# Setup products spread over the first batch's steps, and other step orders for the first and last rounds

**Profiler page.** One profiled execution on the slowest core, in us unless ns is written; L12 is line 12 of the kernel. 1 busy time (PEld: TensorE's weight loads), 2 busy tenths in 40 slices (PEclk: granted clock), 3 DMA queues, 4 the chain that ended last, 5 costly groups with the idle time before them and its releaser, 6 DMA issues. The chain is left out here.

```text
span 2027.6 us, 37522 instructions
## 1 busy us (share of the span) xinstructions
PE 1876.7 (93%) x13657; PEld 1437.7 (71%) x13657; DVE 1341.1 (66%) x3466; ACT 958.4 (47%) x1926; POOL 607.8 (30%) x490
## 2 busy tenths in 40 slices
PE   5699999999999999999999999998987559999998
PEld 4466677676777767777776777776665349999997
DVE  2456576767767676776767677677764566676664
ACT  1244465556556555655655565554442233333332
POOL 0112031212213121221312123031312046777674
PEclk8689899999999999999999999998988769999999
DMA  6232344424244442425344242432120254444231
GB/s 194 83 94 96 122 137 136 140 95 162 84 157 136 138 139 94 162 91 157 128 138 145 88 162 96 137 116 95 61 79 11 73 183 121 95 89 87 43 46 23
DMA packets 205703, 224.85 MB, mean 111 GB/s; under 512 B 15083, under 2 KB 195248, under 8 KB 205520
## 3 DMA queue, kind: packets, MB, share of 16 engines
q1 hardware_dynamic: 191136, 206.40, 31.4%
q0 software_dynamic: 14384, 16.06, 4.9%
HBM read 150.82 MB, written 72.52 MB: 110 GB/s over the span
## 5 line engine op out<-in xcount | busy, mean ns | idle before, releaser
L1262 DVE TENSOR_REDUCE MX<-bank 128x2 f32<-128x512 f32 x768 | 493.3, 684 | 211.4 <-PE bank L898 210.1
L1511 ACT ACTIVATE PT<-bank 128x512 f32<-128x512 f32 x768 | 417.0, 597 | 208.4 <-PE bank L935 203.9
L898 PE MATMUL bank<-KS,QS 32*128 32x256 f32 (+1 forms) x1536 | 193.3, 330 | 32.2 <-DVE MX L1262 22.3
L950 PE MATMUL bank<-PT,VA 128*32 128x256 f32 x3072 | 212.0, 395 | 2.3 <-ACT PT L1511 1.2
L935 PE MATMUL bank<-QM,KS 32*128 32x256 f32 (+1 forms) x1536 | 198.5, 337 | 8.6 <-ACT PT L1511 5.2
L1864 ACT ACTIVATE hid<-bank,b1T 128x512 f32<-128x512 f32 x128 | 87.8, 686 | 226.8 <-PE bank L1816 226.8
L898 PEld LDWEIGHTS bank<-KS,QS 32*128 32x128 f32 (+1 forms) x1536 | 121.3, 193 | 96.9 <-DVE MX L1262 48.3
L935 PEld LDWEIGHTS bank<-QM,KS 32*128 32x128 f32 (+1 forms) x1536 | 118.9, 191 | 93.1 <-issue 45.3
L743 POOL TENSOR_TENSOR rrA<-uwA,cst 128x4 f32<-128x4 f32 x16 | 16.3, 1021 | 431.7 <-DVE uwA L1231 431.7
L1829 PE MATMUL bank<-W2h,hTh 128*128 128x256 f32 x512 | 142.9, 279 | 0.0
L1829 PE MATMUL bank<-W2l,hTh 128*128 128x256 f32 x512 | 141.5, 276 | 0.0
(11 more groups left out here) (332 smaller groups left out, 3756.7 us busy)
## 6 DMA issues: line engine op xcount, KB each, us to landing
W<-in_L_ffn_w_dram SPq DMA_DIRECT2D x48, 1024.0 KB, 7.5
KS<-k_dram SPq DMA_DIRECT2D x64, 512.0 KB, 4.9
QS<-q_dram SPq DMA_DIRECT2D x64, 512.0 KB, 5.9
k_dram<-qTQ SPq DMA_DIRECT2D x32, 256.0 KB, 2.5
q_dram<-pTQ SPq DMA_DIRECT2D x32, 256.0 KB, 2.6
k_dram<-PRP SPq DMA_DIRECT2D x32, 256.0 KB, 2.5
q_dram<-cTP SPq DMA_DIRECT2D x32, 256.0 KB, 2.6
X<-in_x_dram SPq DMA_DIRECT2D x16, 256.0 KB, 2.7
```

The source lines that it names most:

```text
L898: x = mm(halves(u)[:, r, :], Q[strip, slot, r * P:(r + 1) * P], K[strip, slot, :], start=True, stop=True)
L950: x = mm(bank[4][SLOT * j:SLOT * (j + 1), 0:D], V[:, kc, n * per:n * per + SLOT], PT[:, n % 8, kc, :], start=kc == 0, stop=kc == 1, tile_p ...
L1262: v.tensor_reduce(MX[:, slot % 4, j, :], halves(u), AX, ALU.max, negate=True).then_inc(h.maxed, 1)
L1511: s_.activation(PT[:, n % 8, :, :], halves(2 + n % 2), ACT.Exp, scale=h.scale).then_inc(h.exp, 1)
```

**Timings so far.**

| | before |
|---|---|
| median of 3 runs | 2028.9 us |
| profiled execution, its own time | 2029.42 us |
| profiled execution, span | 2027.6 us |
| PE busy | 1876.7 us (93%) |
| VectorE busy | 1341.1 us (66%) |
| ScalarE busy | 958.4 us (47%) |
| mean granted TensorE clock | 0.952 |
| PE busy tenths, 40 slices | `5699999999999999999999999998987559999998` |
| PE clock tenths, 40 slices | `8689899999999999999999999999988769999999` |

**Task.**

```python
x = x + _L0_xattn_ref(ctx, ctx, _layernorm(x), Wk, Wv, bv, Wq, bq, Wo, bo)
x = x + _L0_ffn_ref(_layernorm(x), ...)      # 32 heads, then the batch's expert
x = x + _L1_xattn_ref(_layernorm(x), ctx, Wq, bq, Wk, bk, Wv, bv)
x = x + _L1_ffn_ref(_layernorm(x), ...)      # 16 heads, top-2 of 8 experts
# in _L0_xattn_ref
kp, vp, qp = k @ Wk.T, v @ Wv.T + bv, q @ Wq.T + bq
probs = softmax(qp @ kp.T / sqrt(256))
return (probs @ vp) @ Wo.T + bo
# in _L1_xattn_ref
q, k_ext = h @ Wq + bq, ext @ Wk + bk
scores = concatenate([q . (h @ Wk + bk), q @ k_ext.T])
```

**Change tried.** The loads that the setup needs are put into three groups with a semaphore each (layer A's query and key matrices; the output and value matrices; those of the second cross attention), the small vectors have their own and half of them are issued by ScalarE. The setup's transposes and products are cut into six functions and called from the steps of the first batch in the Q thread; temporary tiles are those of the P thread. VectorE's copies of the results are placed in the same steps. The wait for the remaining weights moves from before the first step to where they are first read. `busy(n)` issues n products of 128 columns into bank 4 whose result nothing reads. FIRST is another text of the same length, 373 letters, the repeats of ORDER fall from 12 to 11, and FOURTH is another text of 612 letters, where before it had 497.

```diff
@@ schedule @@
-    for order in (FIRST, SECOND, THIRD, *[ORDER] * (n - 4), FOURTH, EARLY, LATE, LAST):
+    for order in (FIRST, SECOND, THIRD, *[ORDER] * (n - 5), FOURTH, EARLY, LATE, LAST):
@@ loads @@
-        loads = [(raw[n], rows(...)) for n in raw]
-        loads += [(vecs[2 * i:2 * i + 2, :], ...) for i, n in enumerate(COLS)]
-        loads += [(b1rows[...], ...)]
-        loads.append((rowA[:, 0, :], a["L0_xattn_bo"].partition_broadcast(P)))
+        loads_A = raw_of("WqA", "WkA")
+        loads_B = raw_of("WoA", "WvA") + [(rowA[:, 0, :], a["L0_xattn_bo"].partition_broadcast(P))]
+        loads_C = raw_of("WqC", "WkC")
+        loads_C += [(b1rows[r * NE * FC:(r + 1) * NE * FC, :], ...) for r in range(B // NE)]
+        SET = {n: i + 1 for i, n in enumerate("cols MA qk WoT WA rowA WqT WkT b1T MC qkC bqbk u".split())}
@@ sync @@
-            for dst, src in loads:
-                sp.dma_start(dst, src).then_inc(s_load, 16)
+            for some, landed in ((loads_A, s_rawA), (loads_B, s_rawB), (loads_C, s_rawC)):
+                for dst, src in some:
+                    sp.dma_start(dst, src).then_inc(landed, 16)
+                if some is loads_A:
+                    for dst, src in col_loads[:6]:
+                        sp.dma_start(dst, src).then_inc(s_cols, 16)
@@ tensor, before the rounds @@
-            t.wait_ge(s_load, NLOAD)
...
-            t.transpose(bank[0][:, 0:NV], vecs, ident[0:NV, 0:NV])
-            t.transpose(bank[1][:, 0:P], b1rows, ident).then_inc(s_setpe, 1)
-            turn(2, raw["WoA"]).then_inc(s_setpe, 1)
-            turn(3, raw["WqC"]).then_inc(s_setpe, 1)
-            turn(4, raw["WkC"]).then_inc(s_setpe, 1)
-            product(5, raw["WqA"], raw["WkA"]).then_inc(s_setpe, 1)
...
-            t.wait_ge(s_set, NSET)
-            t.wait_ge(s_rest, NREST)
+            def busy(n):
+                for _ in range(n):
+                    mm(bank[4][:, 0:P], ident, cst[:, C_TRI:C_TRI + P], start=True, stop=True)
+            def set_first():
+                t.wait_ge(s_cols, 16 * len(col_loads))
+                t.transpose(bank[0][:, 0:NV], vecs, ident[0:NV, 0:NV]).then_inc(s_setpe, 1)
+                t.wait_ge(s_rawA, 16 * len(loads_A))
+                product(6, raw["WqA"], raw["WkA"]).then_inc(s_setpe, 1)
+            def set_bias():
+                t.wait_ge(s_set, SET["cols"])
+                # 4 products of one column: WkA with the query bias
...
+            def set_turn():
+                t.wait_ge(s_rawB, 16 * len(loads_B))
+                turn(2, raw["WoA"]).then_inc(s_setpe, 1)
+            def set_values():
+                t.wait_ge(s_set, SET["WoT"])
+                product(7, raw["WvA"], WoT).then_inc(s_setpe, 1)
+                # 4 products of 256 columns: the value bias with WoT
...
+            def set_second():
+                t.wait_ge(s_rawC, 16 * len(loads_C))
+                turn(2, raw["WqC"]).then_inc(s_setpe, 1)
+                t.wait_ge(s_set, SET["rowA"])
+                turn(3, raw["WkC"]).then_inc(s_setpe, 1)
+            def set_rest():
+                t.wait_ge(s_set, SET["qk"])
+                t.transpose(bank[1][:, 0:P], b1rows, ident).then_inc(s_setpe, 1)
+                t.wait_ge(s_set, SET["WkT"])
+                product(6, WqT, WkT).then_inc(s_setpe, 1)
+                # the second cross attention's bias products
...
@@ tensor, lin1: what follows each step of the first batch (all under "if first(b)") @@
+                        busy(8)             # before turn(5, CXA)
+                        set_first()         # after it
+                        set_bias()          # after turn(5, NQ)
+                        busy(4)
+                        t.wait_ge(s_set, SET["MA"])   # before product(5, MA, nTQ)
+                        set_turn()          # after it
+                        busy(3)
+                        set_values()        # after product(5, qTQ, cxTQ)
+                        set_second()        # after turn(5, PRQ)
+                        busy(4)             # after product(5, CXA, pTQ)
+                        t.wait_ge(s_set, SET["WA"])   # before product(5, cTQ, WA)
+                        busy(18)            # after it
+                        busy(4)             # layer B: after turn(5, NQ)
+                        t.wait_ge(s_rest, NREST)      # before product(5, wB["wk"], zTQ)
+                        busy(5)             # after it
+                        busy(5)             # after product(5, wB["wq"], zTQ)
+                        set_rest()          # after product(5, zTQ, wB["wv"])
+                        busy(14)
@@ tensor, scores @@
+                    if n == 0 and first(b):
+                        t.wait_ge(s_set, NSET)
@@ vector @@
-            def setup():
...
+            def set_copy(name, dst, src):
+                v.wait_ge(s_setpe, SET[name])
+                v.tensor_copy(dst, src).then_inc(s_set, 1)
...
+                        set_copy("cols", cols[:, :], bank[0][:, 0:NV])
+                        set_copy("MA", MA[:, :, :], halves(6))
+                        set_copy("qk", qkbias[:, 0:2], bank[1][:, 0:2])
...
@@ scalar @@
-            s_.wait_ge(s_set, NSET)
+            for dst, src in col_loads[6:]:
+                s_.dma_start(dst, src).then_inc(s_cols, 16)
...
+            s_.wait_ge(s_const, 16)
+            s_.activation(stC[:, 16:17], cst[:, 0:1], ACT.Copy).then_inc(s_warm, 1)
```

More of the change, by code:

```diff
@@ L121 @@
 N_R = 1 + N_ROUTE * 2
-FIRST = "STESEQSESQSPSQPTESPQQSSSPPVEEESSPQPQEPETPSSTQEPEVVVQPSSSSTPQEVSSEVPPSVQEPPPPQQPTSVQESQSSSPESEQPPPTVEPSPEETQPEQQPTQVESPSPSVEEVPPEPQPEPVEPETEQQSSPETVTPSEPSPQSSETPVSVEPQSESEVSEPTSESQPESPVESVEPSPTQESVQEPQQSEQSPSQQQQETQPSTPVSEQPEVEPQSEPPTSEPTQPVSPVPEPPESTQPSQPEVSPQEPSPSVPVSTVEPPSPEPEPQSPSPESPSQTEPPQSVPSEPTESPEVSPEQQQQSQPEQQVPEPSEPEQVQPTEQVESEPSEVSETSEVSEQVETPPESQPTESPSVPSEPTS"
+FIRST = "PSSVPQETPTEPSPSSPPSQSSSSSPSQSSQEQVESSVSSSVSQVPEEVSEPPTPPPVVSPTVPPPQPTTSSQQESPQVEPPQVPQVQTEPTSTEQESSPQSQSVPESSQQQPEETEQSTEQSPPPEEEPEEPEPPEPQEEPESQVSTEEPPSPTPSEPEPEPPQPSVEPSESPPPPTQEVSQSEVESQEVSEVQEQPSPQQQQPQPQTSEVPSEQPSESTPSPTSSEVEQESVTEVESSQVQPPQPTESTVPSEQPSVPVSPPEEPPPTEEPVPESEPEQESPQPSEVQSPPQETSPQPQEQQSPSQEQVPEVSPQSEPTPPESVESPQQVSEQETSEPSEVSETQEVSEVSEPPTSQPESTPESVPESPTS"
 SECOND = ""
 THIRD = ""
-FOURTH = "PPPQQPQSEVSPQTESQPPQEVSPQSPVSEQSPEQSETPSEPQVQESPQESTPQEVQPEVQVQEPSPQSEPPQSEPEQTEPVRRPREVRRQSERVSESTQSVESPPETPERRRQSPQTQESPVSERVSEPRRSPRTSPRSRPPSTPESRSEVSEQQPRTQPEVSEQPVSQPSEQPSQESPQEPSQEVSPQRRERRVRPRRRTQPEVEQRRPRRESPRVPRTPEPERERRVSERRPVRESRPVSTPPEQQSPEQRQTPESVRPSRQRREPTQQSPRRRPPESRPSPSTRPEVQRSSEPEVTSVVEEQPQQPSSQPQSQESPPQTPEQSPESSQVTESQQSEVQRERRPQERPRPRERREPRRRPRRVTSEQRERRSVVPQSPVEEESSPTPQSPESPETSPETPPVSEVPSEVPEPSPTSQSEQQTQTPVSQEEVPSEPPPVSEVSPPEEPSQQVVPVQSVSEPEQVEETPQPTSVEPEEPEEESQQQSESSPQPQQS"
+FOURTH = "PPQPPPPQSPQEVSPQSEPQSPTSEVSEQPPTQSEVPQPSEQPESVEQVEPSQPEQPVSETQPESQPESVSEPVETQESQPESVESTQEVSEVSEPTPQPVESPQQTPESQPPQSPSVESQPTPQPPPQSPEQESVEPTQPSVEQSPQESPSQEVSPQPTEQSPQVSQPEQPSQESPTQSEPPESQVSERREVETRPESRRVESPQQQRQQEVSEVERTRSVERPPSEPTSPESVRRPERSTPPTESPSVESPQRRPSEVSPSRPTESRSQEPESQVEQPVQTPSQPRQSEPPQSVQEPQRSRERRRPSETPEVERRQPPRERRRRVRQPSEPVRESPRQTERSVERRSREVSTEQPSPREVETQPRPEVPRPESRRRPRRVSRPQPQTSQRPQPRSEQPRPTQEPREPPEVEQVEQTSSPQPQQPEPQPVQPQVVSSRSRRSPEVERERVEQTEEESPPSRSSERRPRSPRVRQEQETRVESSSEERRRRPSTSVSPSSPTSESPPPETSEVSQETSPPSEVEPPPPPPTEPPPVSPQESPVQQPQQPQQQSPQPTEEQPPTEQVVSPESESESESSVSVSESESEVEEVQETPSEEVSPVTQPQQQQQQE"
 EARLY = ""
@@ L495, in col @@
             return cols[:, i:i + 1]
-        s_const, s_load, s_rest, s_cst, s_setpe, s_set = (sem(n) for n in ("s_const", "s_load", "s_rest", "s_cst", "s_setpe", "s_set"))
+        s_const, s_rest, s_cst, s_setpe, s_set = (sem(n) for n in ("s_const", "s_rest", "s_cst", "s_setpe", "s_set"))
+        s_cols, s_rawA, s_rawB, s_rawC, s_warm = (sem(n) for n in ("s_cols", "s_rawA", "s_rawB", "s_rawC", "s_warm"))
         s_x, s_cxA, s_cxC, s_w, s_store = (sem(n) for n in ("s_x", "s_cxA", "s_cxC", "s_w", "s_store"))
@@ L557, in layers @@
         rows = lambda n: a[n].rearrange("(c p) d -> p c d", p=P)
-        loads = [(raw[n], rows(f"L0_xattn_{n[:2]}" if n[2] == "A" else f"L1_xattn_{n[:2]}")) for n in raw]
-        loads += [(vecs[2 * i:2 * i + 2, :], a[n].rearrange("(c p) -> c p", p=P)) for i, n in enumerate(COLS)]
-        loads += [(b1rows[r * NE * FC:(r + 1) * NE * FC, :], a["L0_ffn_b1"].rearrange("e (f p) -> (e f) p", p=P)) for r in range(B // NE)]
-        loads.append((rowA[:, 0, :], a["L0_xattn_bo"].partition_broadcast(P)))
+        raw_of = lambda *names: [(raw[n], rows(f"L0_xattn_{n[:2]}" if n[2] == "A" else f"L1_xattn_{n[:2]}")) for n in names]
+        col_loads = [(vecs[2 * i:2 * i + 2, :], a[n].rearrange("(c p) -> c p", p=P)) for i, n in enumerate(COLS)]
+        loads_A = raw_of("WqA", "WkA")
+        loads_B = raw_of("WoA", "WvA") + [(rowA[:, 0, :], a["L0_xattn_bo"].partition_broadcast(P))]
+        loads_C = raw_of("WqC", "WkC")
```

(114 more changed lines are left out.)

**After the run.** Run time went down by 1.4%.

| | before | after |
|---|---|---|
| median of 4 runs | 2029.15 us | 2003.68 us (2000.94 to 2015.08) |
| ratio, 95% interval | | 0.9864 (0.9830 to 0.9898) |
| profiled execution, its own time | 2029.42 us | 2001.66 us |
| its span | 2027.6 us | 1999.9 us |
| PE busy | 1876.7 us | 1879.9 us |

The kernel became faster by 25.5 us. PE (TensorE) does more, not less: 130 more matmuls and 3.2 us more busy time, so all of the gain is idle time that went. In the two profiled executions the span is 27.7 us shorter, and PE's idle time fell by 30.9 us, from 150.9 (2027.6 - 1876.7) to 120.0 us (1999.9 - 1879.9).

The account below looks back on a forecast made before the run. PE was taken as over nine tenths busy from about 100 us, so time saved before the first scores shifts everything behind. Terms 18 - 3 + 4 + 5 = 24 us less gave 2005 us, range 1988 to 2022.

Parts of the forecast that it names:

- The earlier start: Start of the kernel: needed loads land near 10 us, first batch's product with MA near 17 us instead of 34.86, minus 18.
- Setup products inside the chain delay it: First batch's chain: the other setup products sit between its steps, partly fill its waits and delay it by plus 3 us.
- The products that nothing reads: At 70 to 80 us: they lift a granted clock of 0.62, only partly on the chain, minus 4 us; own time in waits.
- The last rounds: End, 1550 to 1600 us, PE busy 29.75 of 50 us: another order starts the last batch's chain earlier, minus 5 us.
- another order can only start it earlier: Last batch's own chain (norm 4.7 us, routing tables 9.2 us): no order removes it, an earlier start gives minus 5 us.
- The strongest way to be slower: New texts make engines wait on each other: 15 us given back, 20 added, some 2034 us; slower by over 1%: 0.04.

**Why the prediction was right, and where it was not.**

**What made the kernel faster is that the first batch no longer stands behind the whole setup, neither behind all its loads nor behind all its products.** Before, TensorE waited 14.95 us for the last of the setup loads, ran 14.6 us of setup products, and only then began the first batch. With the loads in groups and the products spread over the first batch's steps, and with the old step orders and no fillers (the products that nothing reads), the kernel took 2012.7 us against 2031.05 us before (ratio 0.9902, 0.9873 to 0.9931): 18.3 of the 25.5 us. With a wait for all loads put at the start of the same kernel it took 2031.02 us (ratio 0.9997), and in the full change that wait cost 17 us (2020.63 against 2003.68 us), with first scores 18.7 us later.

How the 18.3 us divide between the two parts is not shown. The wait that was put back includes the remaining weights, which the kernel before awaited only behind its setup products, when they had long landed (near 24.7 us, with TensorE busy until 29.59 us). So it starts TensorE at 23.42 us instead of 14.95, and this hides what the spreading wins: from the first product to the first scores 50.9 us instead of 61.9. By these rows, an estimate, the spreading is the larger part.

**The earlier start, predicted as minus 18 us: right, and somewhat larger.** The prediction let the needed loads land near 10 us and put the first batch's product with MA near 17 instead of 34.86 us. The last small vectors were there by 8.2 us without fillers, and this product came at 14.40 us with the spread setup alone and at 13.71 us in the full change, 20.5 and 21.2 us earlier.

**Setup products inside the chain delay it, predicted as plus 3 us: right in kind, somewhat too small.** From the product with MA to the first scores the kernel before took 41.9 us (76.80 - 34.86), and the spread setup alone 47.0 us (61.40 - 14.40), 5.1 us more; with all loads awaited it was 3.4 us more (74.35 - 29.05). All of it lies behind the start of layer B's value product (wB_wv), where the last setup function stands in the chain: from there to the first scores it is 15.4 us (46.03 to 61.40) instead of 9.2 us (67.59 to 76.80). Start and delay together were predicted as minus 15 us; at the first scores they measured 15.4 us, and the profiled executions differ by 14.4 us (2029.42 and 2015.04), the medians by 18.3 us.

**The products that nothing reads, predicted as minus 4 us: the mechanism is in the traces, the size is not settled.** Without them the kernel took 2011.77 us instead of 2003.68, and with the old step orders 2012.7 instead of 2005.94 us, so 7 to 8 us by the medians. The intervals of the ratios overlap in both pairs, and in the second the ratios are almost the same (0.9902 and 0.9899). In the traces, without fillers TensorE stands still for 4.32 us before layer B, the granted clock from 30 to 40 us is 0.55, and the two products of layer B that follow take 3.75 and 3.78 us; with fillers in that wait the clock is 1.00 and they take 1.97 and 1.99 us. The prediction expected their own time to fall into waits; that is not wholly so, as the fillers ahead of the first batch made its product with MA 1.4 us later (12.33 to 13.71 us). How much reaches the first scores depends on the order of steps: 8.7 us with the old orders (61.40 to 52.70 us), 1.4 us with the new ones (50.47 to 49.09 us). The page "TensorE: Matmul & The Clock Gate" of the Trainium skill names the halved clock of an idle TensorE as its default state (section "What's actually happening"); the ratio of 3.75 to 1.97 us agrees with it.

**The last rounds, predicted as minus 5 us: wrong.** The step that failed is "another order can only start it earlier". The lead over the kernel before was 33.7 us at batch 11 and 27.5 us at the first product of the mixture of experts, so 6 us were lost there. With the old order of the last rounds put back alone, the kernel took 1994.93 us (1989.98 to 2010.88) against 2003.68 us, with ratios of 0.9862 and 0.9864. Over the eight kernels that were profiled, this way took 502.8 to 508.9 us with the new order and 500.4 to 503.0 us with the old one: no gain in any of them. The two waits that bound the last batch's chain, for its norm and for the routing tables, stayed at 4.7 us and 9.0 to 9.5 us under both orders. In the kernel after, the new order did have less idle time of TensorE in that stretch than the kernel with the old order put back, 76.7 against 80.5 us, yet the same matmuls took 432.31 instead of 420.54 us at a clock of 0.88 instead of 0.91. Whether the new order brings the lower clock about is open: the kernel without fillers, which has it too, had 0.90 and took 502.8 us.

**A term was missing: the new order of the first rounds.** It puts the first scores ahead of the second batch's first steps. With the old orders the first scores come at 52.70 us and the mark of batch 1, one product per batch that serves to compare positions, at 236.98 us; with the new order of the first rounds and everything else equal they come at 48.22 and 227.91 us, 4.5 and 9.1 us earlier. By the medians it is 11.0 us (2005.94 to 1994.93), with overlapping intervals of the ratios (0.9899 and 0.9862). The prediction had no term for it. The granted clock over the 50 us from 200 us on was 1.00 in the kernel after instead of 0.90 in the kernel before as well, and the two were not told apart there.

**The sum was good partly by luck.** The forecast of 24 us met 25.5 us. The early start, predicted at 15 us after the delay, brought 18.3 by the medians, and the fillers some 7 instead of 4. On top of these the new orders brought 2.3 us by the medians (2005.94 to 2003.68), where 5 were predicted, and for another reason: the first rounds, without a term, gained, and the last rounds, with one, did not. The strongest way to be slower, orders in which engines wait on each other, did not come about: with the old orders the kernel was 2.3 us slower, not faster. Its sum was also off: 15 us given back and 20 added to 2029 make some 2049 us, not 2034.

**What to carry to other kernels.**

Before tuning a prologue, ask which loads and which products its first useful step needs, order those first, and give each group its own semaphore: a wait for everything at the start cost this kernel 17 to 18 us. When a block of work is moved, ask which waits it was hiding: the wait for the remaining weights was free behind the setup products and cost 8.5 us of start without them, and an experiment that puts such a wait back tests more than it seems to. A lead won at the start survived here: that of the spread setup alone was 15.4 us at the first scores, 13.7 at batch 11 (1150.18 - 1136.44) and 14.7 at the first expert product (1652.89 - 1638.23). It should be followed by a mark per batch, because gains and losses in later rounds hide in one total. Products that nothing reads made the products behind a wait faster here, and made the first batch later where they stood ahead of it.

**What was not expected of the hardware.**

- In the first microseconds the clock column and the durations disagree. The first 16 matmuls of the fillers take 3.76 us, 0.23 us each, and the 36 before layer B take 4.18 us, 0.12 us each, while the clock column reads 1.00 for 0 to 10 and for 20 to 30 us. The same holds without fillers: with the spread setup alone the product with MA takes 3.65 us at 14.40 us, and products of this shape take 1.89 to 1.99 us between 19 and 30 us, with a column of 1.00 for 10 to 20 and for 20 to 30 us. In this stretch the durations tell more than the column.
- One short dip of the clock has a visible price far from any change: in the kernel after, the marks of batches 3 and 4 are 92.8 us apart where their neighbours are 88 to 89 us apart, with a clock of 0.66 in 440 to 450 us; in the 10 us before, PE was busy for 8.32 us. In the profile of the spread setup with all loads awaited such dips, also of 0.66, stand at 480 and at 750 us. The ten runs without fillers spread from 1998.25 to 2018.8 us; whether such dips make this spread is not shown.
- The clock didn't stay up behind the fillers: in the kernel after, the last of them ends at 49.16 us, PE is busy for 6.13 us from 50 to 60 us, and the clock reads 0.50 from 60 to 70 us.
